# Two layers of gated cross attention: VectorE's additions of pair 6 behind the negation, and 25 filler products instead of 13

### What is the reference?

```python
x = x + tanh(g_xattn[0]) * L0_xattn(layernorm(x), ctx)      # 16 heads of 16, ALiBi, ctx is 1601 x 256
x = x + tanh(g_ffn[0])   * L0_ffn(layernorm(x))             # 6-bit blockwise quantised, 256 x 256
x = x + tanh(g_xattn[1]) * L1_xattn(layernorm(x), ctx, ctx) # 16 heads of 64, 1601 keys
x = x + tanh(g_ffn[1])   * L1_ffn(layernorm(x))             # 8 experts, top 2

def L1_xattn(query, key, value):
    q, k, v = heads(query @ w_q), heads(key @ w_k), heads(value @ w_v)
    attn = softmax(einsum('bhqd,bhkd->bhqk', q, k) * 64 ** -0.5)
    return merge(einsum('bhqk,bhkd->bhqd', attn, v)) @ w_o
```

### Which lines change?

In pair 6 VectorE's own tiles were 3, 5, 7, 9 and 12, added at the units of work behind each tile; they become 7, 9, 11 and 12. The first addition (tiles 7 and 9 together) stands behind the negation of pair 7's maxima, and those of tiles 11 and 12 at the start of pair 7. GpSimd adds seven tiles of pair 6 instead of six. Pair 7 is as before. The first group of fillers has 25 products instead of 13.

```diff
-        SHARED = {L1.iters - 2: (2, 4, 6, 8, 10, 11), L1.iters - 1: (2, 4, 6, 8, 10)}
+        SHARED = {L1.iters - 2: (2, 3, 4, 5, 6, 8, 10), L1.iters - 1: (2, 4, 6, 8, 10)}
...
-        WARM_FIRST, WARM_SCORES, WARM_START, WARM_SPREAD, WARM_OUT, WARM_NORM, WARM_HIGH = 2, 5, 13, 4, (5, 1), 16, 3
+        WARM_FIRST, WARM_SCORES, WARM_START, WARM_SPREAD, WARM_OUT, WARM_NORM, WARM_HIGH = 2, 5, 25, 4, (5, 1), 16, 3
...
-                        if u == 0 and n - 1 in SHARED:
+                        if u == 0 and n == L1.iters - 1:
+                            add_own(n - 1, KT - 2)
                             add_own(n - 1, KT - 1)
...
-                        if n in SHARED and u - 1 in own_tiles(n):
+                        if n == L1.iters - 1 and u - 1 in own_tiles(n):
                             add_own(n, u - 1)
...
                         if u == L1.turn_at - 1 and n + 1 < L1.iters:
                             negate_max(1, n + 1)
+                            if n in SHARED:
+                                add_own(n, 9)
```

### What did one profiled run look like?

The page is one execution under the profiler, slowest core; times in us unless marked ns, Lnnn a source line. Parts: engine busy times, 40 slices in busy tenths (PEclk is TensorE's granted clock), DMA queues, the critical chain, the costliest instruction groups (busy, mean ns, idle before and its releaser), DMA issues.

```text
span 398.4 us, 12134 instructions; the slowest of 8 cores (395.4 to 398.4 us)
## 1 busy us (share of the span) xinstructions
PE 375.8 (94%) x5194; PEld 277.0 (70%) x5194; DVE 297.1 (75%) x508; ACT 241.6 (61%) x455; POOL 167.4 (42%) x177
## 2 busy tenths in 40 slices
PE   5899999999999998799999999999999979999997
PEld 5556433333445865568888988989888768788886
DVE  8789897969666868879788787887878664447753
ACT  2643578896864438676677586675875655234442
POOL 6196000889004003287765637646476444100000
PEclk9899999999999989999999999999999989999999
DMA  6638443330001004103102131031310600000000
GB/s 170 175 78 160 109 131 110 105 109 3 2 2 44 2 10 138 41 2 107 45 5 104 45 107 44 3 108 44 107 33 14 212 0 4 2 0 2 2 0 28
DMA packets 15902, 23.99 MB, mean 60 GB/s; under 512 B 1995, under 2 KB 11276, under 8 KB 15848
## 3 DMA queue, kind: packets, MB, share of 16 engines
q1 hardware_dynamic: 14600, 22.40, 20.1%
q0 software_dynamic: 832, 0.53, 0.6%
q10 hardware_dynamic: 416, 0.28, 0.3%
HBM read 16.81 MB, written 0.26 MB: 43 GB/s over the span
## 4 chain that ended last, share of the span: by engine, by line
PE 75%; DVE 12%; ACT 6%; issue 3%; DMA 3%; SPq 1%; POOL 0%; ACTq 0%; DVEq 0%; POOLq 0%
PE banks L1245 48%; PE banks L1481 11%; PE banks L1418 4%; ACT PB L693 4%; DVE MX L951 3%; PE banks L1397 3%; PE banks L1372 3%; PE banks L1251 2%; DVE MX L959 2%; DMA U<-ctx_t 2%; PE banks L1520 1%; SPq L381 1%; DVE U L1029 1%; DVE WQ L1029 1%; PE banks L1375 1%
## 5 line engine op out<-in xcount | busy, mean ns | idle before, releaser
L579 POOL TENSOR_TENSOR ACC<-ACC,PB 128x512 f32<-128x512 f32 (+1 forms) x77 | 105.2, 1366 | 73.1 <-ACT PB L709 35.5
L951 DVE TENSOR_REDUCE MX<-banks 128x1 f32<-128x400 f32 (+1 forms) x128 | 69.1, 570 | 30.4 <-PE banks L1245 29.9
L709 ACT ACTIVATE PB<-banks 128x512 f32<-128x512 f32 (+1 forms) x104 | 61.1, 594 | 25.1 <-PE banks L1245 24.0
L959 DVE TENSOR_REDUCE MX<-banks 128x2 f32<-128x802 f32 x64 | 61.5, 990 | 10.8 <-PE banks L1372 5.9
L693 ACT ACTIVATE PB<-banks 128x512 f32<-128x512 f32 (+1 forms) x104 | 55.3, 596 | 15.4 <-PE banks L1397 11.7
L1481 PE MATMUL banks<-PB,R 128*64 128x256 f32 (+1 forms) x312 | 42.9, 387 | 0.0
L1245 PE MATMUL banks<-QA,R 128*64 128x256 f16 x312 | 40.6, 277 | 0.5 <-ACT PB L709 0.5
L1245 PE MATMUL banks<-QB,R 128*64 128x256 f16 x312 | 40.5, 276 | 0.0
L1245 PE MATMUL banks<-W1H,CTH 128*64 128x128 f16 (+2 forms) x338 | 37.1, 219 | 0.0
L1245 PE MATMUL banks<-W1H,CTL 128*64 128x128 f16 (+2 forms) x338 | 37.1, 219 | 0.0
L1245 PE MATMUL banks<-W1L,CTH 128*64 128x128 f16 (+2 forms) x338 | 37.1, 219 | 0.0
(11 more groups left out here) (199 smaller groups left out, 816.8 us busy)
## 6 DMA issues: line engine op xcount, KB each, us to landing
S<-w SPq DMA_DIRECT2D x14, 512.0 KB, 5.0
R<-R SPq DMA_DIRECT2D x12, 200.1 KB, 3.1
U<-W1H SPq DMA_DIRECT2D x12, 100.1 KB, 3.4
U<-ctx_t SPq DMA_DIRECT2D x3, 400.0 KB, 9.6
R<-wk SPq DMA_DIRECT2D x2, 512.0 KB, 3.8
R<-wv SPq DMA_DIRECT2D x2, 512.0 KB, 3.8
WQ<-wq SPq DMA_DIRECT2D x2, 512.0 KB, 3.9
WO<-wo SPq DMA_DIRECT2D x2, 512.0 KB, 3.9
```

What stands on the lines that cost most here:

```text
L579: nc.gpsimd.tensor_tensor(out=ACC[0:kr, n % 2, :], in0=ACC[0:kr, n % 2, :], in1=PB[0:kr, s % PR, :], op=ALU.add).then_inc(p_added, 1)
L709: nc.scalar.activation(PB[0:kr, s % PR, :], SBANK[s % 2][0:kr, :], ACT.Exp, scale=L1.scale).then_inc(exp_done[1], 1)
L951: nc.vector.tensor_reduce(MX[:, i, qt, ch:ch + 1], MBANK[c % 2][:, 0:w], axis=AX.X, op=ALU.max).then_inc(mx_reduced[1], 1)
L959: nc.vector.tensor_reduce(MX0[:, h, qt, :, ch], BANKS[PLACE0["m", n, k]][:, :, 0:SPAN], axis=AX.X, op=ALU.max).then_inc(mx_reduced[0], 1)
```

### How long did it take before?

| what | before |
|---|---|
| time, median of 3 | 399.76 us |
| the profiled execution: time, span of its slowest core | 400.22 us, 398.4 us (core 0) |
| spans of cores 0 to 7 | 398.4, 395.4, 396.7, 396.2, 398.0, 395.7, 396.6, 396.4 us |
| TensorE busy, VectorE, ScalarE, GpSimd (core 0) | 375.8, 297.1, 241.6, 167.4 us |
| granted clock from 8 to 18 us | 0.83 on cores 0, 1, 4, 5; 0.66 on 2, 3, 6, 7 |
| granted clock from 130 to 142 and 142 to 156 us | 0.94 and 0.93 on core 0, 0.92 and 0.95 on core 4; 1.00 on the others |
| granted clock from 320 to 332 us | 0.86 on cores 0 and 4; 1.00 on the others |
| ten filler instructions at 43.74 us (chain of waits) | 1.31 us |

### What was expected?

TensorE, busy for 94% of the span, was taken to bound the kernel, with the slowest core setting the time. On core 0, 1.3 + 1.5 + 1.2 = 4.0 us less gave 395.7 us, 394.0 to 397.7 in 8 of 10 cases.

### What happened to the run time?

The edit hardly moved the run time (-0.47%).

The changed kernel takes 398.04 us (median of 9 runs, 397.08 to 399.17), against 400.01 us (399.67 to 400.55, 9 runs) before it. The ratio is 0.9953, with a 95% interval of 0.994 to 0.9967: faster by half a per cent. The gain is 2.0 us where 4.0 had been forecast.

What follows compares the result with a forecast made beforehand.

Steps and rivals of the forecast that it cites:

- The gap in pair 6: Pair 6: additions moved behind the negation leave TensorE idle some 0.3 us instead of 1.79: 1.5 us less on every core.
- The clock behind the gap: Behind pair 6's gap, cores 0 and 4 run at 0.72 over 6 us, costing 1.7 us; ScalarE gives back perhaps 0.5.
- The beginning: Kernel start: with twelve more fillers ending close to 11.4 us, first key products run at 2.4 GHz, for 1.3 us.
- The sum over core 0: On core 0, among the slowest: 1.3 (beginning) + 1.5 (pair 6 gap) + 1.2 (clock behind it) = 4.0 us.
- The loss near 141 us: Cores 0 and 4 lose TensorE's clock near 141 us; this may stay, move or vanish, with no size given.
- The strongest way to the other side: Slow fillers delay key products 1.5 us, the clock still falls in pair 6, ScalarE's order eats the shorter gap: 400.8 us.
- GpSimd's seventh tile: In pair 6, GpSimd's added seventh tile ends before it is needed; no size given.

### Why was the prediction half right?

**The main cause.** The measured gain of 2.0 us (400.01 to 398.04 us) is that of VectorE's additions in pair 6. The gain of the 12 added fillers at the beginning reached the mean core and not the slowest, because the slowest core sets the time, and in each of the 9 runs the slowest had lost TensorE's clock once or twice; in the profiled run it had also waited 2.23 us for a late copy of the first queries. With the additions alone the kernel took 397.81 us, and with the fillers alone 400.24 us (ratio 1.001, 0.9989 to 1.0031). With both it took 398.04 us. With both, and with 30 fillers at the beginning, half of the keys' position rows loaded later and four fillers in an idle stretch near 136 us, it took 395.15 us, and no core lost the clock.

**The gap in pair 6: right.** Forecast was that the negation of the next pair's maxima, freed of VectorE's additions, shortens TensorE's idle time from 1.79 to some 0.3 us, for 1.5 us on every core. It fell to 0.45 us. From layer 1's first scores to the turn of the last maxima a core took 160.7 us before and takes 159.1 us after: 1.6 us (1.5 us on core 0).

**The clock behind the gap: right.** Forecast was 1.7 us back on cores 0 and 4, which lost the clock behind that gap, less 0.5 us that ScalarE's exponentials and conversions would give back. From the turn to the experts' stage core 0 took 27.3 us before, a core without the loss 25.8 us, and all cores now take 26.1 us: 1.2 us gained on cores 0 and 4, and 0.3 us given back on those that had lost nothing. The additions' new order thus gave core 0 the 2.7 us that the sum had for it. With the additions alone the time fell by only 2.1 us, as the slowest core was then another one, which had lost the clock at the beginning and near 141 us.

**The beginning: this step failed.** The sum took 1.3 us for granted on the slowest core: first key products at 2.4 GHz, and behind them a stretch that was taken for TensorE's own work. On core 0 it came true (the products of layer 0's feed-forward that read `FFB_ROW` began at 139.06 us before and at 137.57 us after). But the last of the eight cores got there at 139.87 us before and at 140.35 us after, while the mean core got there 1.0 us earlier (139.16 to 138.20 us). Two things stood in the way.

First, the clock rises at another moment on each core, so the same 25 products took 7.29 us on core 4 and 8.69 us on core 1. Core 4 then idled 2.01 us and ran its key products at 1.2 GHz in part, as before. Second, behind the key products TensorE waits for copies of the first queries, and on two cores these came late: it waited 2.23 us on core 1 and 2.56 us on core 7, where core 0 had waited 0.32 us before. Core 7 kept the clock and still ended 1.7 us behind the best core. On core 1 the clock fell behind the wait as well, for another 1.5 us, and it was the slowest. The late copies need not be the fillers' doing, since with 13 fillers one core of eight waited 1.73 us there; but on these cores they used up what the fillers had gained. With the full change and three quarters of the keys' position rows loaded behind these copies, the wait was at most 0.95 us on every core. The kernel still took 397.98 us: in its profile the copies for the second pair came late instead, and the clock fell at other places.

**The sum over core 0: this step failed with it.** The sum was made on the core that was slowest before. On that core its three terms came to 4.2 us, where 4.0 us was forecast: 1.5 us up to layer 0's feed-forward, 1.5 us from there to the turn in pair 6 without the loss near 141 us, and 1.2 us behind the turn. Core 0 gained 5.2 us because its loss near 141 us, worth 1.0 us, went missing as well, and that was luck. But before the change every core lost the clock at least once (104 of 104 cores in 13 runs; in the profile, all eight at the beginning), so the slowest was one with three losses in 11 of 13 runs. After it 45 of 72 cores lose it nowhere and end near 393.1 us, 22 lose it once, near 394.6 us, and 5 twice, near 397 us. A better typical core with an unlucky one in each run gives 2.0 us instead of 4.0.

**The loss near 141 us.** The prediction said that it may stay, move or vanish, and left it out of the sum. It was on cores 0 and 4 before and on no core of the profile after. It stayed on two cores with the additions alone and on two with the fillers alone. With the full change and three quarters of the position rows loaded later it came on cores 0, 4 and 7, and the two that lost the clock nowhere else ended at 395.1 and 395.6 us instead of 393: 1.0 us of that is the fall, the rest had gone before it, with waits for copies.

**The strongest way to the other side** did not come: the fillers were to hold the key products back by 1.5 us, but these began at 10.69 to 11.43 us, as before (10.69 to 11.41 us). The 400.8 us forecast for that case is not the sum of its terms: from 399.76 us, 1.5 us later with the shorter gap eaten up is 401.3 us. GpSimd's seventh tile held nothing up, as forecast: in the profile after, no engine waits for GpSimd from 318 to 336 us.

### What carries over to other kernels?

On several cores, make the sum for the slowest core of the kernel after, not for the one that is slowest now: list each core's span beside its clock over several runs, and ask which core can still be unlucky. A gain at the beginning moves TensorE's later stages earlier, but not every transfer comes earlier with them; look for the wait that this exposes, and look for it on every core. Where the half clock comes and goes on some cores only, first cover all the short idle stretches that stand ahead of a fall, and only then count what one of them was worth.

### What did the runs show of the hardware?

- The clock fell behind short idle stretches, and not each time. Behind 1.79 us in pair 6 it fell on 4 of 16 cores (the kernel before and the one with the fillers alone); with 0.45 us there, on none of 32 (the other four kernels). Behind 0.91 us near 138 us it fell on 9 of 40 cores (all kernels without fillers there), and on none of eight with four fillers put in. Whether the products on one partition that follow this stretch have a share in it was not tried.
- One such fall costs a core 1.0 to 1.5 us here: 1.5 us behind the late copy (116.35 us against 114.8 us up to layer 0's feed-forward) and 1.0 us near 141 us (24.6 us on core 0 before and 23.6 us after, from that feed-forward to layer 1's scores).
- On eight cores with TensorE busy for 95% of the span, the granted clock stayed at 1.00 from the first key products to the end on every core, in the kernel with 30 fillers at the beginning, later position rows and four fillers near 136 us.
- One issue of a load on SyncE (`U<-ctx_t`) took 2.26 to 2.57 us on three of 48 cores of the six profiled executions, and at most 1.81 us on the others. On these three cores TensorE then waited 1.73 to 2.56 us for the copies of the first queries; only one of the others waited longer than 1.4 us there (1.87 us).
